# The second layer's step in another order on all five engines of a fused two-layer kernel

### Which function is being tuned?

```python
# x: 16 x 256 tokens, 128 wide
xn = layernorm(x)
x  = x + L0_attn(xn) + L0_ffn(xn)      # state-space scan, layer norm (gamma, beta); 8 experts, top 2
xn = layernorm(x)
x  = x + L1_attn(xn) + L1_ffn(xn)

# L0_ffn, per expert e (top 2 of 8 per token, weights gates):
expert_out = normed * gamma[e] + beta[e]
y = einsum('end,ne->nd', expert_out, gates)      # the two weights of a token sum to 1

# L1_attn: causal linear attention, 16 heads of 8
Q, K = feature(x @ Wq), feature(x @ Wk)          # x > 0 ? x + 1 : exp(x)
V    = x @ Wv
Z    = 1 / (sum_d(Q * cumsum(K, axis=heads)) + 1e-6)
out  = (Q[t] @ sum_{s<=t} K[s]^T V[s]) * Z @ Wo + bo
# L1_ffn: x @ U1 @ V1, gelu, @ U2 @ V2
```

### Which lines change?

The second layer's loops are re-ordered on PE, ACT, DVE and POOL. On DVE the sums and statistics of group g+3 are taken in step g (before: group g+2). On PE and ACT the low-rank hidden rows of group g+1 are computed in step g (before: of group g+2). POOL gathers three groups ahead of the first outer product (before: four), and does a group's four outers in a row. The addition of 1e-6 to the denominator moves from DVE to ACT. The state-space layer norm's beta is added to the experts' beta table once on POOL, in place of eight additions to x on DVE. The copies of channels for the convolution move from DVE to ACT.

```diff
 # POOL
+            pool.wait_ge(s_w_in, 16 * 12)
+            pool.tensor_tensor(ebet, ebet, bet_bc[:, :]...broadcast_to([P, E, D]), ALU.add).then_inc(s_ebet_ready, 1)
...
-            for t in range(TILES // 2):
-                gather(t)
-            outer(0, 0)
-            outer(0, 1)
+            for g in range(3):
+                gathers(g)
             roots(1, 3 * GT)
-            outer(0, 2)
+            for q in range(GT):
+                outer(0, q)
             base(2)
-            outer(0, 3)
+            gathers(3)
             for n in range(1, GROUPS):
                 m = n + 1
-                outer(n, 0)
-                outer(n, 1)
                 if m < GROUPS:
                     roots(m, 2 * GT if m + 2 < GROUPS else GT)
-                outer(n, 2)
-                outer(n, 3)
+                for q in range(GT):
+                    outer(n, q)
                 if m + 1 < GROUPS:
                     base(m + 1)
-                if n <= 4:
-                    for t in range(GT):
-                        gather(TILES // 2 + GT * (n - 1) + t)
+                if m + 2 < GROUPS:
+                    gathers(m + 2)
 # PE
-            projections(0)
+            turned_rows(0)
+            pe.wait_ge(s_n_T, 1)
+            for q in range(GT):
+                projected(0, q)
             low_rank(0)
-            hidden_all(0)
-            back_rank(0)
             for g in range(-1, GROUPS):
                 n, m = g + 1, g + 2
                 if g >= 0:
                     running(g, 2)
+                if n < GROUPS:
+                    hidden_pair(n, 0)
+                if g >= 0:
                     running(g, 3)
                 if n < GROUPS:
+                    hidden_pair(n, 1)
                     running(n, 0)
+                    back_rank(n)
                     running(n, 1)
                 if m < GROUPS:
-                    projections(m)
+                    turned_rows(m)
                 if g >= 0:
                     attended(g)
                 if m < GROUPS:
-                    low_rank(m)
+                    pe.wait_ge(s_n_T, m + 1)
+                    projected(m, 0)
+                    projected(m, 1)
                 if g >= 0:
                     combined(g)
                 if m < GROUPS:
-                    hidden_all(m)
-                    back_rank(m)
+                    projected(m, 2)
+                    projected(m, 3)
+                    low_rank(m)
 # ACT: first layer
+                if j == 5:
+                    channels(0)
+                    channels(1)
                 if j in CONV_AFTER:
                     convolved(CONV_AFTER[j])
+                    channels(CONV_AFTER[j] + 2)
...
             convolved(5)
+            channels(7)
 # ACT: second layer
             for g in range(-1, GROUPS):
-                m = g + 2
+                n, m = g + 1, g + 2
+                if g >= 0:
+                    guarded(g)
+                if n < GROUPS:
+                    hidden_out(n, 0)
                 if m < GROUPS:
                     scaled(m)
...
+                if n < GROUPS:
+                    hidden_out(n, 1)
+                    low_rank_back(n)
+                if m < GROUPS:
                     rows_out(m)
                 if g >= 0:
                     attention_out(g)
                 if m < GROUPS:
+                    for q in range(GT):
+                        evicted(m, q)
                     low_rank_out(m)
 # DVE: first layer (channels and shifted taken out), then the second layer
+            def summed(m):
+
+                ahead = (m + 2,) if m + 2 < GROUPS else ()
+                dve.wait_ge(s_base_ready, m - 1)
+                outputs(m, 0)
+                dve.wait_ge(s_x_added, 2 * m + 1)
+                outputs(m, 1)
+                collected(m, ahead)
+                spread_of(m, GT + GT * len(ahead))
+
             feature(0, 0)
             feature(0, 1)
-            collected(1, (2, 3))
-            spread_of(1, 3 * GT)
-
+            key_sums(0)
+            weigh(0)
+            denominator(0)
+            read_out(0, 0)
+            read_out(0, 1)
+            fold(0, 0)
+            fold(0, 1)
+            summed(2)
             for g in range(GROUPS):
                 n, m = g + 1, g + 2
-                ...
+                front = n < GROUPS
                 if front:
                     feature(n, 0)
-                denominator(g)
-                ...
+                    feature(n, 1)
+                read_out(g, 2)
+                fold(g, 2)
                 if front:
-                    feature(n, 1)
-                guard(g)
-                ...
+                    key_sums(n)
+                read_out(g, 3)
+                fold(g, 3)
                 if g:
                     delivered(g - 1)
-                ...
+                invert(g)
                 attention(g)
+                if front:
+                    weigh(n)
+                    denominator(n)
+                if m + 1 < GROUPS:
+                    summed(m + 1)
+                if front:
+                    read_out(n, 0)
+                    read_out(n, 1)
+                    fold(n, 0)
+                    fold(n, 1)
             delivered(GROUPS - 1)
```

More of the change, by code:

```diff
@@ L136, in two_layer_kernel @@
         minus_half = sb("minus_half", [P, 3 * GT])
+        eps_sb = sb("eps_sb", [P, 1])
         xn = xt_sb[:, 0:2 * GT * D].rearrange("p (b q d) -> p b q d", b=2, q=GT)
@@ L279, in two_layer_kernel @@
         s_fold_ready = sem("fold_ready")
-        s_bet_added = sem("bet_added")
+        s_ebet_ready = sem("ebet_ready")
         s_cumk_ready = sem("cumk_ready")
@@ L407, in _ @@
             pool.memset(minus_half[:, :], -0.5)
+            pool.memset(eps_sb[:, :], 1e-6)
             heads = scan_mask[:, :].rearrange("p (a h) -> p a h", h=H)
@@ L456, in shift @@
                 pool.tensor_tensor(rows, rows, eb2[:, bass.ds(e, 1), :].broadcast_to([P, MQ, D]), ALU.add).then_inc(s_xb_ready, 1)
+            pool.wait_ge(s_w_in, 16 * 12)
+            pool.tensor_tensor(ebet, ebet, bet_bc[:, :].rearrange("p (a d) -> p a d", a=1).broadcast_to([P, E, D]), ALU.add)\
+                .then_inc(s_ebet_ready, 1)
             pool.wait_ge(s_xn_out, 64)
@@ L461, in _ @@
                 fetch(j)
-            pool.wait_ge(s_w_in, 16 * 12)
             pool.wait_ge(s_eid_ready, 1)
@@ L521, in outer, with gathers @@
                                    V[n % 2][:, cols].rearrange("p (h e a) -> p h e a", h=H, a=1).broadcast_to(shape), ALU.mult).then_inc(s_kv_ready, 1)
-            for t in range(TILES // 2):
-                gather(t)
-            outer(0, 0)
-            outer(0, 1)
+            def gathers(g):
+                for t in range(GT * g, GT * g + GT):
+                    gather(t)
+            for g in range(3):
+                gathers(g)
             roots(1, 3 * GT)
-            outer(0, 2)
+            for q in range(GT):
+                outer(0, q)
             base(2)
-            outer(0, 3)
+            gathers(3)
             for n in range(1, GROUPS):
                 m = n + 1
-                outer(n, 0)
-                outer(n, 1)
                 if m < GROUPS:
                     roots(m, 2 * GT if m + 2 < GROUPS else GT)
-                outer(n, 2)
-                outer(n, 3)
+                for q in range(GT):
+                    outer(n, q)
                 if m + 1 < GROUPS:
                     base(m + 1)
-                if n <= 4:
-                    for t in range(GT):
-                        gather(TILES // 2 + GT * (n - 1) + t)
+                if m + 2 < GROUPS:
+                    gathers(m + 2)
         @block.tensor
@@ L817, in combined, with hidden_pair @@
                 last.then_inc(s_y_done, 1)
[L819 to L830, removed]
-            projections(0)
+            def hidden_pair(n, p):
+                if not p:
+                    pe.wait_ge(s_pt_ready, n + 1)
+                hidden_rows(n, 2 * p)
+                hidden_rows(n, 2 * p + 1)
+            turned_rows(0)
+            pe.wait_ge(s_n_T, 1)
+            for q in range(GT):
+                projected(0, q)
             low_rank(0)
-            hidden_all(0)
-            back_rank(0)
             for g in range(-1, GROUPS):
@@ L897, in reversed_rows, with channels @@
                 copy(xg_all[:, GT * g:GT * g + GT, :].rearrange("p q d -> p (q d)"), bank[5 + g % 2][:, :]).then_inc(s_rev_ready, 1)
+            def channels(g):
+                if g > 1:
+                    act.wait_ge(s_ssm_done, g - 1)
+                else:
+                    act.wait_ge(s_rev_ready, GROUPS)
+                copy(xc[g % 2][:, :, :], xg_all[:, :, bass.ds(CHD * g, CHD)].rearrange("p t d -> p d t")).then_inc(s_xc_ready, 1)
             def convolved(g, at=5, w=0):
@@ L995, in rows_out, with guarded @@
                 copy(xnT[:, n % 2, :], bank[7][:, :]).then_inc(s_n_T, 1)
-                for q in range(GT):
```

(44 more changed lines are left out.)

### Where does the old version spend its time?

One profiled execution on the slowest core, in us unless ns is written; L12 is line 12 of the kernel. 1 busy time (PEld: TensorE's weight loads), 2 busy tenths in 40 slices (PEclk: granted clock), 3 DMA queues, 4 the chain that ended last, 5 costly groups with the idle time before them and its releaser, 6 DMA issues.

```text
span 564.6 us, 9203 instructions
## 1 busy us (share of the span) xinstructions
PE 468.9 (83%) x2698; PEld 330.3 (58%) x2698; DVE 397.5 (70%) x1118; ACT 263.7 (47%) x629; POOL 299.3 (53%) x283
## 2 busy tenths in 40 slices
PE   1899968999999999999741647888898989698964
PEld 1899957878988988999620313343333434333333
DVE  5998786117677888788847814987877775877582
ACT  0335754666656656666310517454626364516000
POOL 6000007645565656671017787789898989446100
PEclk9999988899999999999966659799989999979795
DMA  8992001292744773731522210001011010000000
GB/s 182 250 300 71 1 0 43 42 276 81 206 126 134 209 216 67 215 38 40 183 75 51 54 39 1 0 21 36 25 33 34 22 48 10 0 20 19 0 20 19
DMA packets 57903, 45.26 MB, mean 80 GB/s; under 512 B 9632, under 2 KB 54176, under 8 KB 57856
## 3 DMA queue, kind: packets, MB, share of 16 engines
q1 hardware_dynamic: 51248, 33.27, 20.5%
q0 software_dynamic: 4544, 9.32, 7.3%
q10 hardware_dynamic: 2064, 2.10, 1.1%
HBM read 35.17 MB, written 9.50 MB: 79 GB/s over the span
## 4 chain that ended last, share of the span: by engine, by line
PE 50%; POOL 26%; DVE 10%; issue 7%; DMA 3%; ACT 2%; SPq 1%; POOLq 0%; ACTq 0%; DVEq 0%
PE psum L708 12%; PE psum L697 12%; POOL w_sb L480 12%; POOL xg_all L519 4%; PE psum L791 4%; PE psum L560 3%; PE psum L561 3%; POOL big L519 3%; PE psum L662 2%; POOL rstd L502 2%; POOL toep L519 2%; PE psum L684 2%; PE psum L795 2%; POOL y_all L490 1%; DMA toep<-impulse_responses 1%
## 5 line engine op out<-in xcount | busy, mean ns | idle before, releaser
L447 POOL DMA_INDIRECT xt<-rows,source x62 | 61.3, 988 | 115.2 <-DVE source L1224 65.1
L480 POOL DMA_INDIRECT w_sb<-slots_out,pos x64 | 69.8, 1091 | 46.5 <-DMA slots_out<-xt 27.9
L708 PEld LDWEIGHTS psum<-w_sb,mid 128*128 128x128 f32 x624 | 75.6, 192 | 2.0
L697 PE MATMUL psum<-xT,mid 128*128 128x256 f32 x312 | 75.9, 387 | 0.7 <-ACT mid L922 0.5
L708 PE MATMUL psum<-w_sb,mid 128*128 x624 | 75.8, 275 | 0.0
L1380 DVE TENSOR_TENSOR toep<-psum,xn_all 128x1024 f32<-128x1024 f32 x32 | 38.3, 1214 | 39.2 <-PE psum L791 20.2
L933 ACT ACTIVATE mid<-psum,b_sb 128x256 f32<-128x256 f32 x156 | 61.6, 478 | 5.5 <-PE psum L697 1.6
L697 PEld LDWEIGHTS psum<-xT,mid 128*128 128x128 f32 x312 | 57.5, 195 | 7.9 <-issue 1.5
L560 PE MATMUL psum<-big 128*128 128x128 f32 (+5 forms) x224 | 46.9, 293 | 12.9 <-POOL big L405 11.9
L561 PE MATMUL psum<-big 128*128 128x128 f32 (+2 forms) x224 | 45.2, 285 | 0.0
L560 PEld LDWEIGHTS psum<-big 128*128 128x128 f32 x224 | 36.1, 203 | 13.1 <-POOL big L401 11.8
(11 more groups left out here) (211 smaller groups left out, 1011.5 us busy)
## 6 DMA issues: line engine op xcount, KB each, us to landing
big<-impulse_responses SPq DMA_DIRECT2D x4, 2048.0 KB, 11.0
toep<-impulse_responses SPq DMA_DIRECT2D x3, 2048.0 KB, 12.2
w_sb<-in_w SPq DMA_DIRECT2D x8, 512.0 KB, 8.4
slots_out<-xt SPq DMA_DIRECT2D x7, 512.0 KB, 4.0
x_all<-in_x SPq DMA_DIRECT2D x4, 512.0 KB, 6.2
rows<-xn_all SPq DMA_DIRECT2D x4, 512.0 KB, 5.7
toep<-impulse_responses ACTq DMA_DIRECT2D x1, 2048.0 KB, 8.0
out_x<-mid SPq DMA_DIRECT2D x8, 256.0 KB, 2.3
```

The source lines that it names most:

```text
L447: pool.indirect_dma_start(out=xt(j)[:, q, :], out_offset=None, in_=xn_dram.ap(), in_offset=bass.IndirectOffsetOnAxis(ap=source[:, MQ * j + ...
L480: pool.indirect_dma_start(out=dst[:, t, :], out_offset=None, in_=slots_out.ap(), in_offset=bass.IndirectOffsetOnAxis(ap=pos[:, k, t:t + 1] ...
L697: last = mm(bank[h][:, MW * c:MW * c + MW], w1s[:, j % 2, f:f + P], xT[:, j % 2, :], start=True, stop=True)
L708: last = mm(bank[2 + j % 2][:, P * q:P * q + P], hT[:, j % 2, c, P * q:P * q + P], w2_sb[:, bass.ds(e, 1), c, :].rearrange("p a d -> p (a ...
```

### How fast was the old version?

| | before |
|---|---|
| median of 3 runs | 565.78 us |
| profiled execution's own time | 566.29 us |
| its span in the trace | 564.6 us |
| PE busy | 468.9 us (83%) |
| DVE busy | 397.5 us (70%) |
| POOL busy | 299.3 us (53%) |
| ACT busy | 263.7 us (47%) |

### What was predicted before the run?

The prediction took POOL to bound the gather steps, with PE close behind, and PE to set the pace behind the last gather. Group 5's outers at 463, plus 50, plus 33 gave 546 us, range 534 to 561.

### Faster or slower?

New time over old: 0.9657, so faster.

| | before | after |
|---|---|---|
| median | 565.81 us (4 runs, 565.73 to 567.64) | 546.83 us (4 runs, 545.54 to 548.16) |
| ratio, 95% interval | | 0.9657 (0.962 to 0.9695) |
| span of the profiled execution | 564.6 us | 546.4 us |
| first gather of the second layer | 293.69 us | 296.72 us |
| first gather to group 5's first outer product | 173.1 us | 169.0 us |

The last two rows are differences of start times in the traces (466.78 - 293.69, 564.6 - 466.78, and the same after). The kernel is 19 us faster. In the traces 4.1 us come ahead of group 5's outer products (the outers, for short) and 17.2 us behind them, less 3.0 us by which the first layer of this one trace is longer. PE's granted clock in it was 0.58 between 85 and 90 us, where it was 1.00 before and where PE runs code that the change leaves as it was; PE came out of that code 2.2 us later than before.

A forecast was written before the change was run, and what follows sets the result against it.

The forecast's parts named there:

- The steps with gathers keep about 27 us: Second layer, while slots are gathered: the same instructions stay on POOL, so gather steps keep about 27 us.
- The start gains 3 to 4 us: Second layer's start: 24 gathers instead of 32 come first, so group 5's outers start at about 463 instead of 466.78.
- Behind the last gather DVE's 12 us chain goes and PE sets the pace: Behind the last gather: DVE's sums move one step earlier, hidden work fills PE's wait, PE then sets 25 us a step.
- The sum: Second layer from group 5's outers to the end: 463 + 50 = 513, then 513 + 33 gives 546 us.
- two steps of 25 us: From group 5's outers at 463 to group 7's: 50 us at PE's pace, so group 7's outers at 513.
- 33 us from its running sums to the end: Last stretch, from group 7's running sums to the end: about 33 us in the old chain, kept and added to 513.
- PE's 22.0 us: Behind the last gather: PE busy 22.0 of 25 us, from which 25 us a step was taken.
- The first layer counts nothing: First layer: folded beta and channel copies on ACT free DVE, but PE is nearly full, so no gain is counted.
- The way to the other side, 574 us: Second layer: new orders lock engines together through DVE's reads; one more us a step over eight steps gives 574; slower 0.07.

### Why was the prediction right?

The kernel went from 565.81 to 546.83 us; 546 was forecast. By the traces 17.2 us of the gain lie behind the start of group 5's outer products, that is, behind the last gather, and 4.1 us ahead of it. The main cause is a pair of re-orderings that only work together. DVE now reads a group's first two PSUM results before it adds the next rows and takes their statistics. On PE the low-rank hidden work has moved from the end of the step into the middle, between running sums, where PE does not wait for its gelu. Behind the last gather PE's idle time fell from 21.4 to 12.7 us, and its busy time from 76.4 to 67.9.

With the order on PE and ACT put back the kernel took 563.08 us, and the hidden rows with their gelu, about 6 us a step, stood in the chain of waits again. With the order on DVE and GpSimd put back it took 594.55 us. From the latter, moving only DVE's two reads ahead of the next rows and statistics gave 558.70 us: the part behind the last gather took 85.3 us, against 97.8 before and 80.7 after, but the part ahead of it took 178.7, against 173.1 and 169.0. So the pair brings 12.6 of the 17.2 us, and the last 11.9 us of the total need the rest of the new order on DVE and GpSimd, which was taken apart only for the gathers. The hidden work was never moved alone; PE and ACT were put back as a whole.

- *The steps with gathers keep about 27 us, because GpSimd does the same work.* Right: 27.7 us after, 27.56 before.
- *The start gains 3 to 4 us.* Right: from the first gather to group 5's outer products 169.0 us instead of 173.1. Its cause was named too loosely. What pays is that eight gathers now stand where GpSimd would wait 6.8 us for statistics: with all 32 gathers put first the kernel took 552.68 us, 5.9 more.
- *Behind the last gather DVE's 12 us chain goes and PE sets the pace.* Right for the most part: the chain from adding group 7's rows to the first PSUM read went from 12.1 to 3.4 us, and PE was busy 23.9 and 24.2 of 25 us in the two stretches from 475 to 525 us. The chain of waits still runs on DVE up to 495.7 us, and on PE from there.
- *The sum: two steps of 25 us put group 7's outer products at 513, and 33 us from its running sums to the end were added.* That this met the time is luck. The forecast took two moments for one. In the kernel before, the two steps lasted 46.8 us, group 7's outer products stood at 513.6 us and its running sums began 18.4 us later. So the sum saved nothing in the two steps, and its gain behind the last gather came from leaving out those 18.4 us. In the kernel after, the two steps lasted 40.8 us, not 50, and the sums came 8.2 us after the outer products, not 0; the errors, -9.2 and +8.2, nearly cancelled. The last 33 us measured 31.7. DVE's shorter chain, the mechanism that was named, is no term of the sum. The 25 us is the length of the stretch in which PE's 22.0 us were read, not that of a step.
- *A term that the sum did not have: TensorE's granted clock.* In the kernel before, PE waited 3.83 us for DVE ahead of 495 us, and in the 5 us from there its clock was 0.50, the 1.2 GHz level; in the kernel after it was 1.00 in every 5 us stretch from 475 to 530. With six filler matmuls in that wait the clock was 1.00 and the next eight matmuls took 3.60 us instead of 6.71, but the filler overran the wait, and the kernel stayed at 565.94 us. How much of the 17.2 us is clock and how much is waiting stays open.
- *The first layer counts nothing.* Right within the scatter: five kernels with the changed first layer began gathering between 292.6 and 294.1 us, the changed kernel's profiled run at 296.7, the kernel before at 293.7. It was not put back by itself.
- *The way to the other side, 574 us: engines that lock each other, with PE's third sum waiting for DVE's late reads.* It exists, in both halves: 594.55 us with PE waiting 7.2 us for such a read in the step looked at, and 563.08 us with a ring of 28.6 to 29.9 us a step through PE, ACT and GpSimd. Scaling the rows ahead earlier on ACT opened that ring, 557.51 us. The change as a whole avoids both: in its second layer PE waits for DVE's reads 3.6 us in all.

### What carries over to other kernels?

Where each engine runs a fixed list, ask of every wait which independent work stands ahead of it and which behind: here the same hidden rows filled the time ahead of a late read, and with them behind it PE stood idle for 24.6 us in four waits. Judge a re-ordering of several engines as one piece, since its halves can be worth -2.6 and +28.9 us when the whole is worth -19. A queue of independent work, here gathers, is best placed where the engine would otherwise wait: eight gathers moved away from such a place cost 5.9 us. And check a forecast's terms against the same stretches of the kernel before: a sum that doesn't give back the old time leaves something out.

### What did the runs show of the hardware?

DVE and GpSimd took longer side by side, which no term of the sum had. DVE's scan took 1.21 us beside the root's few small GpSimd instructions and 3.51 us beside GpSimd's outer products, in the kernel after (timeline):

```profile
464.23 1.21 DVE L1410 TENSOR_TENSOR_SCAN etab<-scan_mask,xn_all 128x512 f32<-128x512 f32 x1
...
490.91 3.51 DVE L1410 TENSOR_TENSOR_SCAN etab<-scan_mask,xn_all 128x512 f32<-128x512 f32 x1
```

In the same trace DVE's product of two SBUF operands in L1414 took 1.03 us with GpSimd idle (at 499.56) and 3.28 us beside outer products (at 471.06), while its reduction of one SBUF operand in L1406 took 1.22 us both ways (at 531.87 and at 466.60). Four outer products in a row took 9.68 us with DVE idle for most of the time, and up to 11.1 us otherwise. The Trainium skill, "SBUF — State Buffer", section "Who interferes with whom", has it that a DVE instruction with two SBUF inputs contends with a GpSimd instruction that reads SBUF; the scan has two such inputs, and the trace agrees in the direction, while no run here isolates it.
